# Another queue for the first tile's maxima, and later preparation of two weight matrices, in a fused attention and feed-forward kernel

**Trace summary.** The page is one execution under the profiler, slowest core; times in us unless marked ns, Lnnn a source line. Parts: engine busy times, 40 slices in busy tenths (PEclk is TensorE's granted clock), DMA queues, the critical chain, the costliest instruction groups (busy, mean ns, idle before and its releaser), DMA issues.

```text
span 214.6 us, 4307 instructions
## 1 busy us (share of the span) xinstructions
PE 156.9 (73%) x1374; PEld 89.9 (42%) x1382; DVE 158.1 (74%) x288; ACT 134.6 (63%) x270; POOL 114.7 (53%) x290
## 2 busy tenths in 40 slices
PE   0004750964969698989898898989989987863773
PEld 0002330742636335555464555546545644522422
DVE  5779970774578769978987997898899894255282
ACT  3115251657656658688778868878787885961432
POOL 4039263305722646685865867586267367357250
PEclk9999999995899969999999999999999999997699
DMA  5856775598530731163053216315400000000000
GB/s 159 257 128 165 242 137 121 193 311 161 107 80 22 153 89 37 54 153 96 26 152 96 80 57 151 75 48 157 94 0 5 22 7 5 26 0 3 24 0 24
DMA packets 15707, 19.95 MB, mean 93 GB/s; under 512 B 2597, under 2 KB 14005, under 8 KB 14677
## 3 DMA queue, kind: packets, MB, share of 16 engines
q1 hardware_dynamic: 11397, 14.43, 28.0%
q10 hardware_dynamic: 4288, 5.24, 7.7%
HBM read 15.20 MB, written 4.19 MB: 90 GB/s over the span
## 4 chain that ended last, share of the span: by engine, by line
PE 26%; POOL 26%; DMA 15%; issue 13%; DVE 10%; ACT 5%; ACTq 2%; POOLq 0%; DVEq 0%
PE psO L480 6%; POOL hw L323 5%; DMA q_stack<-mt 5%; PE psA L450 5%; PE psB L464 5%; DMA w_sb<-in_L_ffn_w_down_dram 5%; POOL hq L1034 4%; DVE mneg L779 3%; DMA k_stack<-k_scratch 3%; PE psG L549 2%; PE psG L586 2%; DVE h L869 2%; DMA k_scratch<-k_parts 2%; POOL hrms L1017 2%; DVE gu L858 2%
## 5 line engine op out<-in xcount | busy, mean ns | idle before, releaser
L779 DVE TENSOR_REDUCE mneg<-psA 128x2 f32<-128x512 f32 x128 | 82.1, 677 | 17.1 <-PE psA L450 16.7
L620 ACT ACTIVATE probs<-psB 128x512 f32<-128x512 f32 x128 | 73.1, 596 | 22.1 <-PE psB L464 21.5
L450 PE MATMUL psA<-k_stack,q_stack 96*128 96x256 bf16 x256 | 52.9, 296 | 19.5 <-DMA k_stack<-k_scratch 19.0
L464 PE MATMUL psB<-q_stack,k_stack 128*128 128x256 bf16 x256 | 50.1, 280 | 9.1 <-DMA q_stack<-mt 7.1
L450 PEld LDWEIGHTS psA<-k_stack,q_stack 96*128 96x128 bf16 x256 | 22.7, 104 | 34.9 <-issue 26.8
L480 PE MATMUL psO<-probs,vt 128*32 128x256 f32 x512 | 36.0, 401 | 1.0 <-ACT probs L620 1.0
L464 PEld LDWEIGHTS psB<-q_stack,k_stack 128*128 128x128 bf16 x256 | 22.7, 100 | 22.1 <-DMA q_stack<-mt 7.6
L323 POOL TENSOR_TENSOR hw<-h,lnw 128x512 f32<-128x512 f32 x15 | 19.1, 1276 | 21.0 <-DVE h L869 12.9
L480 PEld LDWEIGHTS psO<-probs,vt 128*32 128x32 f32 x512 | 13.7, 112 | 14.2 <-issue 7.4
L858 DVE SCALAR_TENSOR_TENSOR gu<-th,psG 128x512 f32<-128x512 f32 x15 | 10.3, 687 | 9.3 <-ACT th L690 9.3
L690 ACT ACTIVATE th<-psG,tscale 128x512 f32<-128x512 f32 x15 | 10.3, 688 | 7.6 <-PE psG L549 7.5
(11 more groups left out here) (138 smaller groups left out, 256.6 us busy)
## 6 DMA issues: line engine op xcount, KB each, us to landing
k_stack<-k_scratch SPq DMA_DIRECT2D x21, 192.0 KB
q_stack<-q_scratch SPq DMA_DIRECT2D x21, 192.0 KB
q_scratch<-q_parts SPq DMA_DIRECT2D x24, 64.0 KB, 2.5
k_scratch<-k_parts SPq DMA_DIRECT2D x21, 64.0 KB, 2.1
w_sb<-in_L_ffn_w_gate_dram ACTq DMA_DIRECT2D x1, 1024.0 KB, 6.2
w_sb<-in_L_ffn_w_up_dram ACTq DMA_DIRECT2D x1, 1024.0 KB, 5.5
w_sb<-in_L_ffn_w_down_dram ACTq DMA_DIRECT2D x1, 1024.0 KB, 9.7
out_dram<-y_sb SPq DMA_DIRECT2D x8, 128.0 KB, 1.9
```

Of the source, the lines that this page charges most:

```text
L450: mm = pe.matmul(psA[n % A_BANKS][:, qt * L:(qt + 1) * L], q_stack[0:A_ROWS, t % NBUF, bh, qt * P:(qt + 1) * P], k_stack[0:A_ROWS, t % NBU ...
L464: mm = pe.matmul(psB[b % 2][:, lt * L:(lt + 1) * L], k_stack[:, t % NBUF, bh, lt * P:(lt + 1) * P], q_stack[:, t % NBUF, bh, :], start=Tru ...
L620: act.activation(probs[:, b % RING, :], psB[b % 2][:, :], ACT.Exp, scale=SCALE).then_inc(s_exp, 1)
L779: dve.tensor_reduce(mneg[:, k % MBUF, QT * (bh % HALF):QT * (bh % HALF + 1)], psA[n % A_BANKS][:, :].rearrange("p (q l) -> p q l", q=QT), ...
```

**Starting point.**

- time, median of 3 runs: 216.76 us (216.07 to 219.4)
- profiled execution: its time / its span: 216.4 / 214.6 us
- busy PE (matmul) / DVE / ACT / POOL: 73% / 74% / 63% / 53% of the span
- the chain that ended last, by engine: PE 26%, POOL 26%, DMA 15%, issue 13%, DVE 10%, ACT 5%
- in it: DMA q_stack<-mt / w_down load / k_stack<-k_scratch: 5% / 5% / 3%
- PE from 21 to 38 us: 8.46 us busy of 17.00
- PE from 89 to 108 us: 17.31 us busy of 19.00

**Task.**

```
def xattn(q, k, v, gamma):            # q = layernorm(x), k = v = ctx_2048
    qk = einsum('bhdq,bhdl->bhql', qh, kh) / sqrt(8)
    return gamma * einsum('bhql,bhdl->bhdq', softmax(qk), vh)

def weight_quant(w):
    s = 1.0 / clip(mean(abs(w)), 1e-5)
    return clip(round(w * s), -1, 1) / s

def ffn(x):                           # bit_linear: activation_quant(x) @ weight_quant(w).T
    h = silu(bit_linear(x, w_gate)) * bit_linear(x, w_up)
    return bit_linear(rms_norm(h, ln_weight), w_down)

x = x + xattn(layernorm(x), ctx_2048, ctx_2048, gamma)
x = x + ffn(layernorm(x))
```

**Change tried.** The DMA that sends the first eight units' maxima (k = 0) goes from the SyncE queue to the ScalarE queue, right behind the copy to `mt`; the other 15 stay on the SyncE queue. The late tiles' x and ctx are loaded in step 21 in place of 29, and w_up follows them in step 22, where it had been loaded in step -4; w_down stays in step 32, all on the ScalarE queue. The sum of w_up moves from step 22 to 48 and that of w_down from 44 to 66, and their other steps with them: the blocks of w_up from steps 36 and 40 to 60 and 62, those of w_down from 60 and 62 to 94 and 98. Gate and up products wait for four blocks in place of six, the down product for the last two, and GpSimd waits for the third mean only at `yscale`.

```
-ACT_W, ACT_LATE, ACT_W_DOWN = -4, 29, 32
+ACT_LATE, ACT_W_UP, ACT_W_DOWN = 21, 22, 32
-ACT_WS, PE_W, DVE_W, POOL_WQ, DVE_WQ = (-8, 22, 44), (3, 26, 46), (3, 26, 46), (22, 28, 54), (25, 34, 58)
-WB = {28: 0, 32: 1, 36: 2, 40: 3, 60: 4, 62: 5}
+ACT_WS, PE_W, DVE_W, POOL_WQ, DVE_WQ = (-8, 48, 66), (3, 51, 69), (3, 51, 69), (22, 54, 70), (25, 58, 75)
+WB = {28: 0, 32: 1, 60: 2, 62: 3, 94: 4, 98: 5}
...
+        def send_rows(eng, k):
+            t, half = divmod(k, 2)
+            eng.wait_ge(s_mtsb, k + 1)
+            eng.dma_start(q_stack[A_ROWS:A_ROWS + PARTS, t % NBUF, half * HALF:(half + 1) * HALF, :]
+                          .rearrange("c b (q l) -> c (b q) l", q=QT), mt[:, k % 2, :]).then_inc(s_mrow[half], DMA)
...  (sync)
-                if k is not None:
-                    (wait and dma_start as in send_rows)
+                if k:
+                    send_rows(sp, k)
...  (tensor, first gate product)
-                            pe.wait_ge(s_wT, len(WB) - len(WB_ON_DVE))
-                            pe.wait_ge(s_wTd, len(WB_ON_DVE))
+                            pe.wait_ge(*w_copied(2))
+                            pe.wait_ge(*w_copied(3))
...  (tensor, down product)
+                    pe.wait_ge(*w_copied(4))
+                    pe.wait_ge(*w_copied(5))
...  (scalar)
-                if m == ACT_W:
-                    act.wait_ge(s_first, 2 * PARTS * DMA)
-                    act.wait_ge(s_stack[0], 2 * PARTS * DMA)
+                if m == ACT_W_UP:
                     load_w(act, 1)
...  (scalar, behind the copy to mt)
+                    if k == 0:
+                        send_rows(act, k)
...  (gpsimd, a_sig of the first tile)
-                            pool.wait_ge(s_wm, 3)
+                            pool.wait_ge(s_wm, 2)
...  (gpsimd, ahead of yscale)
+                    if u == 0:
+                        pool.wait_ge(s_wm, 3)
```

**Effect.** Slower: a run takes 1.9% more time than it did.

| | before | changed |
|---|---|---|
| time, median of 4 runs | 216.44 us | 220.1 us (219.54 to 221.67) |
| ratio | | 1.0187, 95% interval 1.0118 to 1.0255 |
| profiled execution, span | 214.6 us | 219.8 us |

The account below looks back on a forecast made before the run. Where the change acts, transfers were taken to bound the kernel; step 47 about 7.5 us earlier and 3.5 us paid back later gave -7.5 + 3.5 = -4 us: 212.7 us, 8 times in 10 between 208.5 and 217.5.

Parts of the forecast that it names:

- ScalarE's stand for w_down: Between unit 16's scores and step 47: this stand goes and two blocks of w_up leave, another 3.5 us gained.
- First step that failed: First eight units' maxima: with nothing in front of them on the ScalarE queue, they land near 30 us.
- Second step: Scores of unit 16, started at 38.70 us before: their stacks land at 34.5 us, a gain of about 4.
- Third step: Behind step 47, where engines have little slack: work on one more matrix costs 3.5 us, partly hidden.
- About a microsecond: Behind step 47: TensorE stands this long at each sum, within the 3.5 us paid back.

**Why the prediction was wrong.**

212.7 us had been forecast and 220.1 us were measured. The main cause of the measured outcome is the later preparation of the two weight matrices. Done alone, with every load and the first maxima left as they were, it made the kernel slower by 2.27% (ratio 1.0227, 1.0167 to 1.0286); the whole change made it slower by 1.87% (1.0187, 1.0118 to 1.0255). The engines work through numbered steps in order; a unit is one of the 128 pairs of batch and head.

- **What was right.** ScalarE's stand for w_down did go. From the scores of unit 16 (step 32) to step 47 the changed kernel took 47.00 - 38.28 = 8.72 us in place of 51.46 - 38.70 = 12.76 us, a gain of 4.0 us where 3.5 had been forecast. That later preparation would be paid in a fuller stretch was named too.
- **First step that failed: the maxima of the first eight units would land near 30 us, because the ScalarE queue has nothing in front of them.** They landed at 37.0 us, 8.70 us after their issue. Moved alone to that queue, they needed 10.26 us, as against 10.50 us behind the stacks on the SyncE queue, and the time stayed (ratio 1.0025, 0.9979 to 1.0072). What holds them is the second tile's stack loads, issued before them on whichever queue: with those loads issued behind the maxima they were there within 4.9 us, and with only x, ctx and w_up kept away they still needed 7.25 us. The Trainium skill, "DMA: Bandwidth & Descriptors", section "Issuing engines are not separate DMA queues", states that DMAs started by several engines run on the same DMA engines and interleave. The trace agrees, 10.26 us against 10.50. The same page, section "Queues, rings and completion order", has the semaphore increment of a DMA land only after every earlier write of that DMA engine, across its queues. Here the greater part of the wait came ahead of that: with the maxima alone on the ScalarE queue, issued at 27.07 us, this queue moved no packet until 34.3 us and its last by 37.4 us. Whether they waited at the DMA engines or before reaching them, no run here shows.
- **Second step: unit 16 would gain about 4 us.** Its scores began at 38.28 us in place of 38.70. This follows from the first step: they did not wait for their stacks, but stand three steps behind the shifted scores that waited for the maxima until 37.03 us. Step 47 therefore came 4.46 us earlier and not 7.5. The traced execution of the changed kernel had begun 1.37 us late, ahead of any changed instruction; set against that, the two gains are 1.8 and 5.8 us.
- **Third step, and the one that turned the sign: the payback, priced at 3.5 us.** Step 47 was 4.46 us early; the maxima of unit 31 were 0.77 us early, those of unit 39 1.84 us late and those of unit 55 3.48 us late, so 7.9 us were paid. The forecast counted one sum of 1.91 us behind step 47, where two went: w_up's from step 22 to 48 and w_down's from 44 to 66. "About a microsecond" of standing at each sum was 3.39 us for w_up and 1.42 us for w_down. At w_up's, ScalarE had 2.20 us to wait for the normalised x of the fourth tile before it could start the sum, which was not in the forecast, and 1.89 us to sum. At w_down's, GpSimd's 1.97 us of rounding came directly ahead of its chain for the first tile's feed-forward part, but that chain began only 0.47 us after its input was ready; later a block copy held TensorE 1.31 us. With both sums cut to 256 of 2048 elements per partition the loss went (ratio to the kernel before 0.9981, 0.9934 to 1.0027), so by the times the sums carry the greater part of it. The trace of that kernel does not show where: its execution, 2.5 us over the median, still took 47.49 us from the maxima of unit 23 to those of unit 55, against 46.94 in the changed kernel and 41.35 before, as TensorE now stood 2.79 us for the maxima of units 16 to 23. With only w_down's preparation late the kernel was slower by 1.16% (0.41% to 1.91%), so w_up's is not all of it. From the maxima of unit 47 to those of unit 55 all five traced kernels with w_down late took 10.33 to 10.35 us and the three others 8.67 or 8.68, so these 1.7 us belong to w_down; they stay with short sums, and all five have the stand of 1.31 us at the block copy.

The profiled spans differ by 5.2 us, of which the traces place 2.1 us between the maxima of units 7 and 55. 1.37 us came before any changed instruction, and 1.58 us behind the last unit's maxima, where the granted clock was 0.82 in the changed kernel and 0.91 before. I take these two for differences between executions. It was not tried by itself, but the changed kernel with x, ctx and w_up loaded later fits: it reached the maxima of unit 7 at 25.23 us (before 25.10, changed 26.47) and took 37.45 us behind the last unit's (before 37.11, changed 38.69).

**What to carry to other kernels.**

A wait named after a small DMA may be the price of the bulk loads issued before it: here another queue did not help (10.26 us against 10.50), another order of issue did (at most 4.9 us). Work that runs in a start-up stand can be cheap there, and moving it out cost 2.27% of the time here; before such work is moved into the full stretch, go through each engine's list there and price the whole in-order chain at its new place (what stands ahead of the sum, who waits for its result, whose chain the rounding precedes), not the instruction alone.

**What the runs showed of the hardware.**

A stand of TensorE can cost more than its length. Windows of the kernel before, then of the changed kernel, around the stands at the sums (columns: stretch, us, then busy us and instructions of PE, PEld, DVE, ACT and POOL, granted clock, DMA share, GB/s):

```profile
47.00:51.00 4.00, 0.61 (x4) 0.31 (x4) 2.71 (x12) 2.07 (x3) 1.57 (x3) 0.72 0.82 164
51.00:55.40 4.40, 4.36 (x28) 2.33 (x28) 1.31 (x4) 2.18 (x6) 3.23 (x10) 0.50 0.86 149
55.40:60.00 4.60, 3.99 (x39) 2.27 (x37) 3.63 (x6) 4.12 (x9) 2.88 (x3) 0.98 0.45 108
```

```profile
46.00:53.00 7.00, 3.08 (x32) 1.88 (x33) 4.15 (x13) 3.79 (x7) 4.45 (x11) 0.99 0.79 181
53.00:60.00 7.00, 6.78 (x37) 3.16 (x37) 3.56 (x7) 4.46 (x11) 3.27 (x3) 0.52 0.40 94
60.00:69.00 9.00, 6.74 (x72) 4.33 (x76) 5.80 (x14) 6.70 (x12) 1.83 (x5) 1.00 0.05 13
```

After the stand of 3.39 us TensorE ran at a mean granted clock of 0.52, so nearly all of the time at its lower level of 1.2 GHz, for 7 us: 37 matmuls in 6.78 busy us. Before the change the clock fell while TensorE still stood for w_down (0.72 from 47 to 51 us), and TensorE then worked 4.4 us at 0.50. The Trainium skill, "TensorE: Matmul & The Clock Gate", Part 1, has an idle engine come back at half clock; both traces agree. How much of the loss between units 23 and 31 is this clock was not measured by itself.
